# A MetaFormer block on one core: norm sums turned in 32x32 blocks by VectorE, a new order of steps, and two pieces of work on other engines

## The edit

1. **Turning.** The sum matmuls read every fourth block of 32 tokens (`every`), so that the sums of token block k land on 32 partitions, and one VectorE transpose in 32x32 blocks puts tokens on partitions. It reads PSUM itself. The evictions `se`, `stc`, `s2e` and the TensorE transposes `tr`, `stt`, `t2` are gone. The router reads the logits from that copy, so the projection `pj` of the next group has an earlier release.
2. **Start.** For group 0 the sums of x are issued ahead of those of the squares (`sx`), the raw dt gets matmuls and a transpose of its own (`dt`, `dt1`), and the power on GpSimd is replaced by a square root on ScalarE (`sr`), a reciprocal and a widening copy on VectorE (`rw`). The taps are made and turned in two parts, each waited for by itself. The loads are in another order, and the second half of group 1's tile is issued from ScalarE's queue, behind `sq0`. The weights `w1` are centred by four matmuls on quarters of the array, and the second copy's experts stand in another order (`place`).
3. **States** are evicted by ScalarE in two instructions (`kvc`).
4. **Residual.** ScalarE adds c0 to the input (`xc`), VectorE only multiplies (`x2`), and GpSimd adds the two in halves (`xp`).
5. **End.** The last two weightings come before the wait for GpSimd's last sum, and the two last sums after it.
6. **PLAN** is written in a new order for all of this. Of its lines one may stand for all:

```diff
-m12 a12 d22 h32 u23 m22 u42 a22 h23 d32 h42 u33 m32 u52 a32 m03 d42 h52 a03 d13 u62 m13 h33 m42 a13 d23 h62 u43
...
+a33 d43 h72 a62 u63 m43 d53 h63 a43 d72 m53 u73 a53 m72 d63 h73 a72 m63 d73 a63 st2 m73 a73 st3
```

The core of the rest:

```diff
+        def every(t, k):
+
+            return t[:].rearrange("p (j k t) -> p k j t", k=TJ, t=BC)[:, k]
 
...
                                  x_v[g, q]).then_inc(d_x[g], 16)
 
             load(0, (0,))
+            sp.dma_start(wxz_raw[:, 1], twice(W_in[0:DI, :])).then_inc(d_proj, 16)
             sp.dma_start(cw_x[:], cw_v[0:DI, :]).then_inc(d_proj, 16)
-            sp.dma_start(wxz_raw[:, 1], twice(W_in[0:DI, :])).then_inc(d_proj, 16)
             sp.dma_start(w1[0:C, :, :], W1.rearrange("e c f -> c e f")).then_inc(d_w1, 16)
-            load(1)
+            sp.dma_start(wbd_raw[:], twice(W_in[2 * DI:2 * DI + BC + NH, :])).then_inc(d_wbd, 16)
+            load(1, (0,))
...
             sp.dma_start(alog[:], rows(A_log, P)).then_inc(d_dt, 16)
+            sp.dma_start(cb_x[:], column(conv_b)[0:DI, :]).then_inc(d_cb, 16)
             for i in range(GI):
-                sp.dma_start(cw_bc[BC * i:BC * i + BC, :], cw_v[DI:DI + BC, :]).then_inc(d_bc, 16)
-            for i in range(GI):
-                sp.dma_start(cb_bc[BC * i:BC * i + BC, :], column(conv_b)[DI:DI + BC, :]).then_inc(d_bc, 16)
-            sp.dma_start(cb_x[:], column(conv_b)[0:DI, :]).then_inc(d_bc, 16)
```

```diff
+                elif step == "xp":
+                    if g > 1:
+                        pool.wait_ge(summed[0].sem, summed[0].at(g - 2, 1))
+                        pool.wait_ge(stat2.sem, stat2.at(g - 2, 1))
+                        pool.wait_ge(normed2.sem, normed2.at(g - 2, 1))
+                    pool.wait_ge(xo_dve.sem, xo_dve.at(g, 1))
+                    pool.wait_ge(xc_in.sem, xc_in.at(g, 1))
+                    for half in (slice(0, L), slice(L, HT)):
+                        pool.tensor_tensor(x2[p][:, half], xo[p][:, half], xin[g][:, half], ALU.add).then_inc(x2_pool.sem, 1)
                 elif step == "pw2":
...
+                elif step in ("tea", "teb"):
+
+                    n = int(step == "teb")
+                    act.wait_ge(i_tT, n + 1)
+                    act.activation(wT[:, 4 * n:4 * n + 4, :].rearrange("p t o -> p (t o)"), pe_[n][:],
+                                   ACT.Copy).then_inc(i_wT, 1)
...
+                    if g == 0:
+                        act.dma_start(xin[1][C:2 * C, :].rearrange("c (b l) -> c b l", b=2), x_v[1, 1]).then_inc(d_x[1], 16)
+                elif step == "sr":
+                    act.wait_ge(var_eps.sem, var_eps.at(0, 4))
+                    act.activation(sd[:], ve[0][:], ACT.Sqrt).then_inc(i_sd, 1)
...
+                elif step == "kvc":
...
+                    act.wait_ge(kv_ps.sem, kv_ps.at(g, 1))
+                    for b in range(2):
+                        act.activation(kv[p][:, b, :], b0[:, L:L + DI], ACT.Copy, scale=own[:, b:b + 1]).then_inc(kv_in.sem, 1)
+                elif step == "xc":
...
+                    act.activation(xin[g][:], xin[g][:], ACT.Identity, bias=c0[:, 0:1]).then_inc(xc_in.sem, 1)
```

```diff
-                    dve.wait_ge(stat1_t.sem, stat1_t.at(g, 1))
-
-                    dve.tensor_copy(t1[p][:], b1[:, 0:2 * P].rearrange("p (m j r) -> p m j r", m=2, r=BC)
-                                    [:, :, :, 0:2 + 2 * E]).then_inc(c.sem, 1)
+                    dve.wait_ge(stat1.sem, stat1.at(g, 1))
+
+                    dve.transpose(t1[p][:].rearrange("p m j r -> p (m j r)"), b0[:, 0:2 * P]).then_inc(c.sem, 1)
...
+                elif step == "rw":
+
+                    dve.wait_ge(i_sd, 1)
+                    dve.reciprocal(r1[0][:], sd[:]).then_inc(rstd.sem, 1)
+                    dve.wait_ge(rstd.sem, rstd.at(0, 1))
+                    dve.tensor_copy(r1w[0][:].rearrange("p (t c) -> p t c", c=C), bcast(r1[0], C)).then_inc(wide.sem, 1)
...
+                elif step == "dt1":
+                    if g == 0:
+                        dve.wait_ge(i_dt, 1)
+                        dve.transpose(t1[0][:, 0].rearrange("p j r -> p (j r)"), pr[0][:, 0:P]).then_inc(i_dtT, 1)
+                        dve.wait_ge(i_dtT, 1)
...
+                    dve.transpose(tg[p][:].rearrange("p j r -> p (j r)"), pr[1][:, 0:P]).then_inc(c.sem, 1)
+                    s4 = tg[p][:]
...
+                    if step + str(g) == LAST_WEIGH:
+
+                        dve.wait_ge(summed[ln].sem, summed[ln].at(0, E - 1))
+                        for k, (bank, half) in enumerate(parts):
                             dve.wait_ge(gated[ln].sem, gated[ln].at(0, E + k))
-                            dve.wait_ge(summed[ln].sem, summed[ln].at(0, E - 1))
                             dve.tensor_tensor(acc[p][:, half], acc[p][:, half], tmp[ln][e % 2][:, half],
                                               ALU.add).then_inc(summed[ln].sem, 1)
```

```diff
+                elif step == "wa":
...
+                    for n in range(2):
+                        for r in range(2):
+                            rows_r, out_r = slice(C * r, C * r + C), slice(C * (r ^ n), C * (r ^ n) + C)
+                            ins = pe.matmul((pr[1], pm[2])[r][out_r, :], centring[rows_r, rows_r],
+                                            w1[rows_r, E // 2 * n:E // 2 * n + E // 2, :].rearrange("p e f -> p (e f)"),
+                                            start=True, stop=True)
+                    ins.then_inc(i_w1_ps, 1)
...
+                elif step == "sx":
+
+                    pe.wait_ge(d_x[0], 32)
+                    pe.wait_ge(i_pool, POOL_LN)
+                    for k in range(TJ):
+                        pe.matmul(b0[BC * k:BC * k + BC, 0:P], sums[:, 0, :], every(xin[0], k), start=True, stop=True)
...
+                    if g > 0:
+                        pe.wait_ge(d_x[g], 32)
                         pe.wait_ge(i_act, 4)
-                    elif g == 1:
-                        pe.wait_ge(i_dve, 8)
-                        pe.wait_ge(i_act, 5)
-                    else:
-                        pe.wait_ge(kv_in.sem, kv_in.at(MIX_PREV[g], 1))
+                    if g == 1:
...
                     for m, src in enumerate((xin[g], sq[p])):
-                        for j in range(TJ):
-                            ins = pe.matmul(b0[BC * j:BC * j + BC, P * m:P * m + P], sums[:, 1 * (1 - m), :],
-                                            src[:, P * j:P * j + P], start=True, stop=True)
+                        for k in range(TJ) if g > 0 or m == 1 else ():
+                            ins = pe.matmul(b0[BC * k:BC * k + BC, P * m:P * m + P], sums[:, 1 * (1 - m), :], every(src, k),
+                                            start=True, stop=True)
                     ins.then_inc(stat1.sem, 1)
...
+                elif step == "dt":
+                    pe.wait_ge(i_act, 4)
+                    pe.wait_ge(d_x[0], 32)
+                    for k in range(TJ):
+                        ins = pe.matmul(pr[0][BC * k:BC * k + BC, 0:P], sums[:, 1, :], every(xin[0], k), start=True, stop=True)
+                    ins.then_inc(i_dt, 1)
                 elif step == "rb":
                     pe.wait_ge(wide.sem, wide.at(g, 1))
+                    if g == 1:
+                        pe.wait_ge(i_wT, 2)
+                    elif g > 1:
+                        pe.wait_ge(g_dve.sem, g_dve.at(MIX_PREV[g], 1))
```

296 lines of the change are left out of this document (129 added, 167 removed).

## The computation

```python
x = x + conv_block(_ln_c(x))        # mixer
t = _to_tokens(x)
t = t + ffn(_ln_t(t))               # 8 experts, the two best of each token
# conv_block:
z, xBC, dt = split(W_in @ x)        # 128, 160 and 8 channels
xBC = silu(depthwise3x3(xBC) + conv_b)
dA  = softplus(dt + dt_bias) * exp(A_log)
KV  = einsum('bln,blhd->bhnd', Bm, xs * dA)
y   = einsum('bln,bhnd->blhd', Cm, KV) + xs * D
out = W_out @ layernorm(y * silu(z))
# ffn, for each expert e:
acc += gate_e * (gelu(xf @ w1_e + b1_e) @ w2_e + b2_e)
```

## Where the time went without the edit

| | before |
|---|---|
| median of 3 runs | 165.59 us (165.59 to 166.17) |
| the profiled execution | 165.56 us |
| its span in the profile | 163.7 us |
| TensorE busy | 148.7 us, 91% |
| VectorE busy | 111.1 us, 68% |
| ScalarE busy | 95.7 us, 58% |
| GpSimd busy | 83.2 us, 51% |
| mean busy share of the DMA queues (q1, q10) | 27.6%, 1.3% |
| share of the chain that ended last: TensorE, VectorE, SyncE's queue, ScalarE | 58%, 21%, 7%, 4% |

### One profiled run, no edit

One profiled execution on the slowest core, in us unless ns is written; L12 is line 12 of the kernel. 1 busy time (PEld: TensorE's weight loads), 2 busy tenths in 40 slices (PEclk: granted clock), 3 DMA queues, 4 the chain that ended last, 5 costly groups with the idle time before them and its releaser, 6 DMA issues.

```text
span 163.7 us, 3294 instructions
## 1 busy us (share of the span) xinstructions
PE 148.7 (91%) x1119; PEld 59.2 (36%) x1119; DVE 111.1 (68%) x292; ACT 95.7 (58%) x186; POOL 83.2 (51%) x150
## 2 busy tenths in 40 slices
PE   6989999999999977999999997968988999999940
PEld 2453445535554354343435332223232222222210
DVE  1755966787899985798998489973647943445360
ACT  1561488078733778883958845745556577563520
POOL 7640650453208304176821955624749455789960
PEclk9999999999999999999999999999999999999998
DMA  3801600000000006930002980202980028920004
GB/s 100 197 9 15 165 28 0 2 6 2 0 4 0 0 8 185 242 89 2 4 0 99 232 186 7 62 4 94 238 194 0 11 61 223 236 59 0 4 0 128
DMA packets 9658, 11.87 MB, mean 72 GB/s; under 512 B 4130, under 2 KB 7594, under 8 KB 9642
## 3 DMA queue, kind: packets, MB, share of 16 engines
q1 hardware_dynamic: 8448, 11.05, 27.6%
q10 hardware_dynamic: 1194, 0.61, 1.3%
HBM read 10.48 MB, written 1.18 MB: 71 GB/s over the span
## 4 chain that ended last, share of the span: by engine, by line
PE 58%; DVE 21%; SPq 7%; issue 6%; ACT 4%; DMA 1%; POOL 1%; DVEq 0%; ACTq 0%
PE pe L1163 10%; PE pe L1148 8%; PE pe L1036 5%; PE pm L1148 5%; PE pm L1036 5%; PE pm L1163 4%; DVE bcc L662 3%; PE pr L1099 3%; PE pm L1046 2%; DVE tmp L929 2%; PE pm L1075 2%; PE pr L1086 2%; PE pm L1054 2%; ACT hid L635 2%; PE pr L1108 1%
## 5 line engine op out<-in xcount | busy, mean ns | idle before, releaser
L462 POOL TENSOR_TENSOR acc<-acc,tmp 128x256 f32<-128x256 f32 x54 | 38.3, 734 | 13.6 <-DVE tmp L929 12.8
L635 ACT ACTIVATE hid<-pe,b1T 128x512 f32<-128x512 f32 x48 | 30.2, 681 | 11.6 <-PE pe L1148 11.5
L929 DVE SCALAR_TENSOR_TENSOR tmp<-pe,b2T,gates 128x512 f32<-128x512 f32 x24 | 17.9, 748 | 16.4 <-PE pe L1163 16.4
L1148 PE MATMUL pe<-fst,w 64*128 64x512 f32 x96 | 26.7, 631 | 1.0 <-ACT hid L635 0.9
L1163 PE MATMUL pe<-hid,w 128*32 128x512 f32 x192 | 25.5, 601 | 0.7 <-DVE tmp L929 0.7
L1036 PE MATMUL pm<-pad,wT 64*128 64x512 f32 x108 | 25.2, 601 | 0.0
L662 DVE SCALAR_TENSOR_TENSOR bcc<-bcp,cw_bc,bcc 128x256 f32<-128x256 f32 x32 | 16.2, 505 | 0.9
L444 POOL TENSOR_TENSOR rg<-ge,halves 128x8 f32<-128x8 f32 x4 | 6.6, 1654 | 18.8 <-DVE ge L882 18.8
L407 POOL TENSOR_TENSOR r<-ve,halves 128x8 f32<-128x8 f32 x4 | 6.9, 1723 | 15.6 <-DVE ve L786 15.6
L1036 PEld LDWEIGHTS pm<-pad,wT 64*128 64x128 f32 x108 | 9.8, 185 | 11.2 <-issue 10.3
L635 ACT ACTIVATE hid<-pm,b1T 128x512 f32<-128x512 f32 x16 | 10.1, 684 | 6.3 <-PE pm L1148 5.6
(11 more groups left out here) (225 smaller groups left out, 238.3 us busy)
## 6 DMA issues: line engine op xcount, KB each, us to landing
gates<-cwd SPq DMA_DIRECT2D x32, 256.0 KB, 6.0
xin<-in_x_dram SPq DMA_DIRECT2D x7, 128.0 KB, 3.0
out_dram<-acc SPq DMA_DIRECT2D x6, 128.0 KB, 2.4
w<-in_L_ffn_W_dram SPq DMA_DIRECT2D x2, 256.0 KB, 4.0
w<-in_L_ffn_W_dram ACTq DMA_DIRECT2D x1, 256.0 KB, 4.0
xin<-in_x_dram ACTq DMA_DIRECT2D x1, 128.0 KB, 2.7
cwd<-cwS SPq DMA_DIRECT2D x4, 32.0 KB
out_dram<-acc ACTq DMA_DIRECT2D x2, 64.0 KB, 2.4
```

The source lines that it names most:

```text
L462: ins = pool.tensor_tensor(acc[p][:, half], (x2 if e == 0 else acc)[p][:, half], tmp[ln][e % 2][:, half], ALU.add)
L635: act.activation(hid[ln][e % 2][:, q, :], expert_banks(g)[q][:], ACT.Gelu, bias=b1T[:, e:e + 1]).then_inc(hid_in[ln].sem, 1)
L929: dve.scalar_tensor_tensor(out=tmp[ln][e % 2][:, half], in0=bank[:, half], scalar=b2T[:, e:e + 1], in1=gates[p][:, e, half], op0=ALU.add, ...
L1148: ins = pe.matmul(expert_banks(g)[q][:], w1[half, e, :], fst[p][half, :], start=True, stop=True)
```

## On the chip

Run time went down by 2.5%.

| | before | changed |
|---|---|---|
| median, runs of one comparison | 165.78 us (165.56 to 167.24, 6 runs) | 162.04 us (161.31 to 163.79, 6 runs) |
| ratio | 1 | 0.9754, 95% interval 0.9714 to 0.9794 |

The change makes the kernel 2.5% faster. The forecast was 160.5 us. The measured time lies in the range, 1.5 us above the point.

What follows compares the result with a forecast made beforehand. From `z0` on TensorE's queue of matmuls was taken to bound the kernel, busy 128.01 of 134.85 us. 165.56 - 1.3 - 3.5 - 0.6 + 0.3 + 0.4 - 0.4 = 160.5 us, range 157.4 to 163.8.

Steps and rivals of the forecast that it cites:

- The start: Before `z0`: first convolution row 1.0 us earlier, `xs0` ahead of the silu of B and C; -1.3 us (-0.6 to -2.0).
- TensorE's transposes: After 23 us: two `tr`, four `stt` and four `t2` leave TensorE's queue, 3.54 us of work; -3.5 us.
- the 0.6 of `t2`: TensorE's wait for ScalarE's eviction of the sums ahead of `t2` goes with that eviction; -0.6 us.
- fourth rival: No effect, 165.3 us: the start waits for the same loads, transposes were hidden in gaps that stay; chance 0.04.
- first rival: 163.5 us: TensorE's saved time becomes waits on VectorE, delayed by GpSimd's eight halves of the residual; chance 0.16.
- The new order as such: The reordered list of steps: same work ahead of the same waits, no row tells its sign; 0 us.
- second rival: 157.4 us: new order and shorter norm chains halve TensorE's remaining 6.24 us of gaps, 3.1 us; chance 0.13.
- States on ScalarE: Two ScalarE evictions of 0.28 us replace one of 0.42, and ScalarE's queue is entered ahead of `y`; +0.3 us.
- Residual on GpSimd: Two GpSimd halves replace 0.90 us of VectorE ahead of `sq2`, `s2`; one tap delay of 0.35 us allowed; +0.4 us.
- third rival: Slower, 169.0 us: the residual sticks in GpSimd's queue behind a power, 2.2 us longer per group; chance 0.07.
- The end: After the last matmul: both weightings ahead of the wait, last sums end at 159.5 instead of 159.93; -0.4 us.
- VectorE's transposes: Taken as 0.42 us for 256 columns, 0.29 for 128; VectorE relieved by 0.8 us per group; worth 0.

Runs made afterwards that it cites:

- the first trace: First profile of the changed kernel, taken from its longest run, in which TensorE's granted clock fell at the start: 163.79 us.
- three of the parts: Kernel before, in its old order, with the sums turned by VectorE, the states on ScalarE and the new end: 167.71 us, ratio 1.0128.

## Afterwards

### Why the prediction was right, and where it was not

The direction was right and the time within the range, but the sum came out near the measured time partly by luck, since its terms erred in both directions. By the spans, of the one trace at the fast end:

| step | predicted | measured |
|---|---|---|
| start, at `z0` | -1.3 | -0.96 |
| stretch to the last matmul, all terms | -3.4 | -1.75 |
| tail | -0.4 | -1.59 (-0.7 to -1.6 over the traces) |
| sum | -5.1 | -4.3 |

- **The start: the time nearly right, the path partly by luck.** The times are near (9.14 for 9.2, 12.35 for 12.1, `xs0` 21.21 for 20.9). But the load of group 1's second half was issued at 4.24, at the start of `sq0` and not behind it at 5.51, and took 4.88 us, longer than the upper bound of 4.35; the two errors cancel. And the norm's own chain, which I had at 11.5 and called covered by 0.6, ended at 12.30, 0.05 us behind group 1's sums: it released the first row, by way of the load of w1 and the taps, which the step-by-step list does not have. That `xs0` in the old list takes the gain away was confirmed by the kernel with the turning alone (`z0` at 23.21 with a first row at 12.40). "As long as the granted clock stays 1.00" was the weak clause: in the first trace it did not, and the cover that I named, taps and sums, did not cover the wait for w1.
- **"TensorE's transposes: -3.5", and the 0.6 of `t2`: the work went, the price was wrong.** TensorE's busy time fell by 2.82 us in the changed kernel and by 2.45 with the turning alone, so the work itself was smaller than 3.54. In the old list the 2.45 gave 0.39 in the stretch and 0.6 in the time. I had written "a queue of matmuls with 6.84 us of gaps" and then charged each matmul at its full length, as if the gaps stayed. They are waits for other engines with times of their own, so a shorter queue meets them earlier. This is what my fourth rival said (165.3), and for the turning alone (165.38) it was right. The first rival also had saved TensorE time turn into waits, but on VectorE; the wait that grew most was for ScalarE's gelu.
- **"The new order as such I set at 0": the step that failed most, as far as the runs can tell.** Without it, three of the parts lose 2.1 us. With it, the start and the residual, they gain 0.0257 x 166 = 4.3. In the stretch and the tail that is 3.68 + 1.57 us. I had taken "the same work ahead of the same waits" from looking at two engines. Two other queues counted, which I had not looked at: the table loads on ScalarE, and the two stores on SyncE ahead of the last one. My second rival had the list closing 3.1 us of gaps. Against the three parts in the old list 3.22 are closed, by list, start and residual together, but against the kernel before the gaps did not shrink, they grew by 1.07. So the rival was not right either.
- **"States on ScalarE: +0.3": wrong in both lists.** -1.6 us in the new one, +2.8 in the old, by the ratios (-0.9 and +1.74 in the stretches of the traces). I priced the two evictions and the entry to the queue, and never asked what stands behind them there. The term is not one number.
- **"Residual on GpSimd: +0.4": about right, with a slip in the text.** The 5.9 us that I took from the rule would give 165.56 - 5.5 + 5.9 = 166.0, not the third rival's 169.0. The stretch is 0.7 us longer with it in both pairs of traces (133.10 against 132.41 with the old number of `busy`, 133.08 against 132.41 with more), and the times are level within 0.3%. One tap is delayed, by half a microsecond, and other steps of VectorE more, as told above; whether any of this reaches TensorE was not followed. The slower rival's jam behind a power did not come.
- **"The end: -0.4": the change of steps as predicted, its worth wrong.** The sums came 0.5 earlier and the time did not move, since SyncE's queue ended last. The tail's real gain came with the list.
- **VectorE's transposes: their lengths right, the relief not.** 0.449 and 0.315 us, within 0.03 of the estimates. But VectorE was to be relieved by 3.3 us, and its busy time in the stretch fell by 0.48 (96.02 to 95.54). With the turning alone it rose by 3.1 (to 99.12), where 0.5 per group was reckoned.
- **The range.** Its lower end was said to be also the start's lower end with no cost of the two moves, less half the rest of the gaps. That sum is 160.5 - 0.7 - 0.7 - 3.1 = 156.0, not 157.4.

What stays open: the new list by itself could not be run, since its places are for steps that the old kernel has not. How the 3.68 us of the stretch divide among list, start and residual is known only in that undoing the residual makes the stretch shorter, not longer, and that undoing the states costs 0.9 of it.

### What to carry to other kernels

Where the order of every engine's queue is written by hand, a part of a change has no price of its own: the same two evictions made one kernel 1 to 2 us faster and the other 2 to 3 us slower, and in the slower one the largest loss was what stood behind them. Before moving work to an engine, read what is queued behind its new place there, table loads and DMA issues first, and ask when each of them starts if the moved step has to wait. And do not charge work removed from a 95% busy engine at its full length; take it at full price only where the waits behind it move along. When parts of a sum are read from one trace, look at other traces first for how well each part repeats.
